# The last stage of three groups moved beside the last group's recurrence, and the recurrence's projection moved beside the next norm

## The diff under test

1. The last stage (norm, FK, FR, FV, output) of groups 0, 1 and 2 no longer runs right after their recurrence. The rows x1 of groups 0 and 1 are written to DRAM; group 2's stay in X.
2. It runs beside the last group's recurrence instead, in the order of groups 2, 0, 1 (`LAST`), in pieces that a table gives to the recurrence's steps (`AHEAD`): TensorE does the pieces of entry i before it sums step i. Group 2's norm and FK are done earlier still, among the last group's P1, P2 and P3.
3. At the border of groups 1 to 3, WO's four products stand between the transposes of the next mixes' norm, and VectorE adds, norms and mixes for the next group first; the sum with WO follows.
4. The deferred stage norms on ScalarE (`last_norm`), with a shift from GpSimd (`last_std`); the final sum of its first three groups is done by GpSimd (`last_add`). It uses buffers of attention weights that are no longer needed.
5. SyncE issues the WO piece before it waits for the recurrence's output, and the weights of FK, FR and FV are each waited for alone. In the MLP, ScalarE's decay copies stand between the single gelus, no longer after every fourth.

```diff
-W_MLP, W_POST, W_PRE = list(range(0, 8)), list(range(12, 16)), list(range(8, 12))
+LAST = [2, 0, 1, 3]
 def pieces_of(g):
-    return [*(W_MLP if g < NG else []), *(W_POST if g > 0 else []), *(W_PRE if g < NG else [])]
+    if g == NG:
+        return [(kind, k) for k in range(NG) for kind in (["wo"] if k == NG - 1 else []) + ["fk", "fr", "fv"]
+                if (kind, k) != ("fk", 0)]
+    return MLP_P + ([("wo", 0)] if g > 0 else []) + PRE_P[0:2] + ([("fk", 0)] if g == NG - 1 else []) + PRE_P[2:4]
+AHEAD = {0: [("fr", 0, 0), ("fr", 0, 1), ("fr", 0, 2), ("fr", 0, 3)], 1: [("fv", 0, 0), ("fv", 0, 1)],
+         2: [("fv", 0, 2), ("fv", 0, 3), ("ln", 1)], 4: [("fk", 1, 0), ("fk", 1, 1)], 5: [("fk", 1, 2), ("fk", 1, 3)],
...
+         RS: [("fv", 2, 0), ("fv", 2, 1), ("fv", 2, 2), ("fv", 2, 3)]}
...
+            def border(g):
...
+                w = weights(g, ("wo", 0))
+                pe.wait_ge(og_ready, g)
+                recurrence_out(g, w, 0)
+                recurrence_out(g, w, 1)
+                pre_cols(g, 0)
+                pre_cols(g, 1)
+                recurrence_out(g, w, 2)
+                pre_cols(g, 2)
+                pre_cols(g, 3)
+                recurrence_out(g, w, 3)
+                piece_done(g, ("wo", 0))
...
                 for i in range(RS):
+                    last_stage(p + 1, AHEAD.get(i, []))
                     pe.wait_ge(scan_step, p * RS + i + 1)
...
+            def last_std(k):
+                for b in range(GB):
+                    inv_std("post", k * GB + b + 1, b)
...
+            def last_add(k):
+                for b in range(GB):
+                    evacuated(pool, ("FV", k, b))
+                    nc.gpsimd.tensor_tensor(last_rows(k, b), last_rows(k, b), RR[b], ALU.add).then_inc(ffn_ready, 1)
...
+            def last_norm(k):
+                for b in range(GB):
+                    act.wait_ge(shift_ready, k * GB + b + 1)
...
+                    nc.scalar.activation(xf[b], last_rows(k, b), ACT.Identity, bias=shift[:, b:b + 1],
+                                         scale=rstd["post"][:, b:b + 1]).then_inc(xn_ready["post"], 1)
...
+                    for i in range(RS):
+                        if i > 0:
+                            decays_after(p, (i - 1) * UNITS, i * UNITS)
+                        if i == 0:
+                            last_gate(0)
+                        elif i in (2, 8):
+                            last_norm(1 if i == 2 else 2)
+                            last_cols(1 if i == 2 else 2)
+                        elif i in (4, 5, 10, 11):
+                            last_keys(1 if i < 8 else 2, 2 * (i % 2), 2 * (i % 2) + 2)
+                        elif i in (6, 7, 12, 13):
+                            last_gate(1 if i < 8 else 2, 2 * (i % 2), 2 * (i % 2) + 2)
...
+            def border(g):
+                mlp_add(g, 0)
+                mlp_add(g, 1)
+                pre_apply(g, 0)
+                mlp_add(g, 2)
+                pre_apply(g, 1)
+                if g > 0:
+                    recurrence_add(g - 1, 0)
...
+                    for i in range(RS):
+                        if i in (1, 7):
+                            last_stats(1 if i == 1 else 2)
+                        if i in (2, 3):
+                            last_out(0, 2 * (i % 2), 2 * (i % 2) + 2)
+                        elif i in (9, 10):
+                            last_out(1, 2 * ((i + 1) % 2), 2 * ((i + 1) % 2) + 2)
+                        if i in (4, 10):
+                            last_mixes(1 if i == 4 else 2)
+                        units(p, i * UNITS, (i + 1) * UNITS)
```

More of the change, by code:

```diff
@@ L139, in build @@
         rstd = {p: sb(f"rstd_{p}", [LQ, GB]) for p in PH}
+        shift = sb("shift", [LQ, GB])
         X = sb("X", [LQ, 2 * GB, D])
@@ L388, in step, with weights, piece_done, channels_out @@
                     denominators(n)
-            def weights(g, k):
-                at = PIECE0[g] + k
+            def weights(g, piece):
+                at = PIECES.index((g, piece))
                 pe.wait_ge(ring_in[at % SLOTS], (at // SLOTS + 1) * 16)
                 return ring[:, at % SLOTS, :, :]
-            def piece_done(g, k):
-                piece_over[PIECE0[g] + k] = (psum_ready, tiles.done)
-            def channels_out(names, w, src, blocks=None):
+            def piece_done(g, piece):
+                piece_over[PIECES.index((g, piece))] = (psum_ready, tiles.done)
+            def channels_out(names, w, src):
                 for e in range(E):
                     k = wide()
[L401 to L406, removed]
+                    closed(product(bank[k][:, 0:T], [(w[:, c, e * P:(e + 1) * P], src[:, c, :]) for c in range(E)]),
+                           names[e], k)
             def mlp(g):
@@ new lines, in mlp, with pre_cols, recurrence_out @@
+                        piece_done(g, ("pj", m))
+            def pre_cols(g, b):
+                pe.wait_ge(xn_ready["pre"], g * GB + b + 1)
+                k = wide()
+                rows_to_cols(k, xn_pre[b], ("LN", "pre", g, b))
+            def recurrence_out(g, w, b):
+                k = wide()
+                closed(product(bank[k][0:LQ, :], [(C[0][:, c, b * LQ:(b + 1) * LQ], w[:, c, :]) for c in range(E)]),
+                       ("WO", g - 1, b), k)
+            def border(g):
+                if g == 0:
+                    for b in range(GB):
+                        pre_cols(g, b)
+                    return
+                w = weights(g, ("wo", 0))
[9 more added lines that the diff above has]
+                piece_done(g, ("wo", 0))
@@ new lines, in last_keys @@
+            def last_keys(k, lo=0, hi=E):
+                for e in range(lo, hi):
+                    name = ("FK", k, e)
+                    if k > 0:
+                        ready(act, ("FV", k - 1, GB - 1))
+                    ready(act, name)
+                    nc.scalar.activation(KK[:, e, :], tile(name)[:, 0:T], ACT.Relu).then_inc(freed(name), 1)
+                for e in range(lo, hi):
+                    evacuated(act, ("FK", k, e))
+                    nc.scalar.activation(KK[:, e, :], KK[:, e, :], ACT.Square).then_inc(kk_ready, 1)
@@ L1133, in mix_block, with shift_and_mix @@
                     scalar=col(name, e), in1=XAs[:, e, :, :], op0=ALU.mult, op1=ALU.add)
-            def shift_and_mix(which, g, dst, name, done):
-                own.step(nc.vector.tensor_copy(XA[:, :, :, 0], shc[:, which, :, g * GB:(g + 1) * GB]))
+            def shift_and_mix(g):
+                own.step(nc.vector.tensor_copy(XA[:, :, :, 0], shc[:, 1, :, g * GB:(g + 1) * GB]))
                 own.settle()
```

451 lines of the change are left out of this document (261 added, 190 removed), and 3 rows, old and new, of the table AHEAD.

## The program it belongs to

```python
# layer 0, cross attention and MLP
x1 = x + cproj(softmax(q(ln(x)) k(ctx)) v(ctx))
h  = x1 + proj(gelu(fc(ln2(x1))))
# layer 1, a recurrence with data-dependent decay
xa = ln1(h);  sx = shift(xa) - xa                      # "the mixes"
xxx = tanh((xa + sx * maa_x) @ maa_w1)                 # W1
xk, xw, xv, xr, xg = xa + sx * (maa_stack + xxx @ maa_w2)
w = exp(-exp(time_decay + tanh(xw @ td_w1) @ td_w2))
r, k, v, g = xr @ Wr.T, xk @ Wk.T, xv @ Wv.T, silu(xg @ Wg.T)
s = k[:, None] * v[None, :] + w[:, None] * s           # 112 steps in time, 32 heads of 16x16
og = groupnorm(out) * gn_w + gn_b
x1 = h + (og * g) @ Wo.T                               # "WO"
xc = ln2(x1); sx2 = shift(xc) - xc                     # "the last stage", from here
rr = sigmoid((xc + sx2 * ffn_maa_r) @ Wfr.T)           # "FR"
kk = square(relu((xc + sx2 * ffn_maa_k) @ Wfk.T))      # "FK"
out = x1 + rr * (kk @ Wfv.T)                           # "FV"
```

## Where the time went without the edit

| | us |
|---|---|
| three runs | 2010.25, 2015.81, 2030.77 |
| median | 2015.81 |
| the profiled execution | 2021.98 |
| its span, first to last instruction | 2020.2 |
| TensorE busy (matmuls) | 1784.4 (88%) |
| VectorE busy | 1176.1 (58%) |
| ScalarE busy | 637.1 (32%) |
| GpSimd busy | 223.3 (11%) |
| mean granted TensorE clock | 0.92 |

### One profiled run, no edit

How to read it: one execution, slowest core, us unless ns; L and a number is a source line. 1 busy time by engine, 2 the same in 40 slices (tenths; PEclk the granted TensorE clock), 3 DMA queues, 4 the chain that set the end, 5 groups by cost and what they waited for, 6 DMA issues and landing times.

```text
span 2020.2 us, 18127 instructions
## 1 busy us (share of the span) xinstructions
PE 1784.4 (88%) x6760; PEld 883.8 (44%) x6760; DVE 1176.1 (58%) x1649; ACT 637.1 (32%) x1480; POOL 223.3 (11%) x317
## 2 busy tenths in 40 slices
PE   6999998999999979999999979989779889856447
PEld 3555443445554433455554433445434334422223
DVE  1233002339988853449988654279988633299951
ACT  2566211136652112246641131256621131101011
POOL 1010000122210010122110010221200101100000
PEclk9999998799999989899999988999979987967868
DMA  7000021151102122341102321430012312400011
GB/s 234 26 26 21 22 83 63 62 160 33 40 27 77 63 99 81 96 125 40 53 14 71 105 76 60 128 97 32 14 34 84 103 47 85 146 25 21 7 57 39
DMA packets 73608, 135.15 MB, mean 67 GB/s; under 512 B 16241, under 2 KB 26993, under 8 KB 73521
## 3 DMA queue, kind: packets, MB, share of 16 engines
q1 hardware_dynamic: 59808, 101.05, 15.6%
q0 software_dynamic: 10496, 29.34, 4.7%
q10 hardware_dynamic: 3216, 3.60, 0.6%
HBM read 111.95 MB, written 22.02 MB: 66 GB/s over the span
## 4 chain that ended last, share of the span: by engine, by line
PE 68%; DVE 19%; issue 5%; DMA 3%; ACT 2%; ACTq 1%; POOL 1%; SPq 0%; DVEq 0%; POOLq 0%
PE bank L270 48%; PE bank L433 10%; DVE C L1079 5%; PE bank L497 3%; DVE sm L1020 3%; DVE C L1069 2%; PE bank L312 2%; DMA ring<-in_stream 2%; DVE YB L1091 1%; PE bank L304 1%; DVE C L1083 1%; DMA s<-in_ctx 1%; PE bank L324 1%; ACT XA L809 1%; PE bank L511 1%
## 5 line engine op out<-in xcount | busy, mean ns | idle before, releaser
L270 PE MATMUL bank<-C,ring 128*128 128x448 f32 x640 | 265.2, 577 | 17.9 <-DVE C L1131 17.9
L1079 DVE TENSOR_TENSOR_SCAN C<-XA,C 128x896 f32<-128x896 f32 x112 | 222.6, 2022 | 27.5 <-ACT XA L843 27.5
L433 PE MATMUL bank<-ring,HT 128*112 128x512 f32 x512 | 222.3, 592 | 0.0
L1020 DVE CUSTOM_DVE_ANT_0 sm<-bank,maskb 112x375 f32<-112x375 f32 x256 | 124.0, 541 | 166.5 <-PE bank L304 166.5
L270 PE MATMUL bank<-ctx_t,Wk 128*128 128x375 f32 x512 | 194.3, 504 | 13.4 <-DMA Wk<-in_wk 11.0
L270 PE MATMUL bank<-SX,ring 128*128 128x448 f32 x512 | 196.8, 543 | 7.8 <-ACT SX L809 7.8
L270 PEld LDWEIGHTS bank<-C,ring 128*128 128x128 f32 x640 | 128.5, 203 | 153.5 <-issue 149.6
L270 PE MATMUL bank<-Wv,ctx_t 128*125 128x512 f32 x384 | 182.3, 600 | 0.4 <-ACT C L809 0.4
L270 PE MATMUL bank<-ring,C 128*112 128x512 f32 x256 | 129.5, 662 | 56.1 <-issue 43.6
L312 PEld LDWEIGHTS bank<-ident,sm 112*125 112x125 f32 x768 | 123.5, 192 | 122.5 <-ACT sm L824 59.1
L830 ACT ACTIVATE probT<-bank 125x336 f32<-125x336 f32 x256 | 114.0, 445 | 145.8 <-PE bank L312 143.4
(11 more groups left out here) (132 smaller groups left out, 2056.4 us busy)
## 6 DMA issues: line engine op xcount, KB each, us to landing
ring<-in_stream SPq DMA_DIRECT2D x64, 1024.0 KB, 5.5
ctx_t<-in_ctxT SPq DMA_DIRECT2D x16, 750.0 KB, 5.0
rkw_scratch<-HT POOLq DMA_DIRECT2D x48, 224.0 KB, 2.7
rkw<-rkw_scratch POOLq DMA_DIRECT2D x32, 224.0 KB, 3.1
HT<-in_x SPq DMA_DIRECT2D x16, 224.0 KB, 5.3
X<-in_x SPq DMA_DIRECT2D x16, 224.0 KB, 6.1
v_scratch<-HT POOLq DMA_DIRECT2D x16, 224.0 KB, 2.6
VB<-v_scratch SPq DMA_DIRECT2D x4, 896.0 KB, 7.1
```

The costliest lines, as they stand in the source:

```text
L270: last_ = nc.tensor.matmul(out_ap, pairs[k][0], pairs[k][1], start=(k == 0), stop=(k == len(pairs) - 1))
L433: last_ = nc.tensor.matmul(bank[SC[b]][0:LQ, :], HT[:, c, b * LQ:(b + 1) * LQ], w[:, c, :], start=(m == 0 and c == 0), stop=(m == 3 and c ...
L1020: nc.vector.tensor_tensor_reduce(out=sm[0:LQ, slot, :], in0=tile(name)[0:LQ, 0:LK], in1=maskb[:, n % 2, :], scale=-SCALE, scalar=3.0e38, o ...
L1079: own.step(nc.vector.tensor_tensor_scan(out=part, data0=wrep[:, i % 2, :], data1=part, initial=0.0, op0=ALU.mult, op1=ALU.add))
```

## Forecast, written ahead of the run

TensorE and its list order were taken to bound borders and mixes, VectorE the last recurrence. Terms -159 - 2 + 10 + 27 + 35 - 2 = -91 us gave 1931 from the profiled 2022; forecast 1928 us, range 1898 to 1968.

## Measured

The edit saved 5.4% of the run time.

| | before | after |
|---|---|---|
| median of the runs in one study | 2018.86 | 1910.08 (1905.38 to 1916.20) |
| ratio, 95% interval | | 0.9459 [0.9402, 0.9516] |
| the profiled execution, span | 2022.0, 2020.2 | 1916.2, 1914.3 |
| TensorE, VectorE, ScalarE, GpSimd busy | 1784, 1176, 637, 223 | 1749, 1166, 647, 271 |
| mean granted TensorE clock | 0.92 | 0.94 |

The change makes the kernel 5.4% faster. The forecast was 1928 us; the same ratio on the median of the front table gives 1907. Two further samples of the unaltered changed kernel came to 1906.21 (ratio 0.9393) and 1912.26 (0.9464). The sum of the forecast was made against one profiled execution: -91 us forecast, -105.8 measured.

What follows compares the result with a forecast made beforehand.

Steps and rivals of the forecast that it cites:

- three borders: Borders of groups 1 to 3, from first WO product to end of W1B: 27 instead of 80 us each, 159 us less.
- group 0's border: Only interleaving of sums, statistics and norm, where VectorE waited 4.3 us for ScalarE: 2 us less, bounds 0 and 4.3.
- clock of the mixes, groups 1 and 2: W1B to P4: without the dense FR and FV block leading in, 5 us slower in each group, +10; bounds 0 and 8.4 each.
- group 2's norm and FK in the last mixes: Last group's mixes: P2 17 us behind P1, 14 more than before, plus FK's 12.0 to 14 us; +27, bounds 20 and 32.
- last recurrence: Last group's recurrence: VectorE's added work 28.5 us, 3 us waiting for FV, 3 to 4 for slow matmuls; +35 us.
- end, with norm and gate: After the last recurrence: the 5.3 us weight wait before FR goes, norming four sequences first costs about 3.5; net -2 us.
- Rival 3: At the borders, hand-overs add their waits in series: 45 us a border, +54 us, 1982 us; chance 0.05.
- rival 5: The moved work is worth nothing, as TensorE has the same products and is 88% busy: about 2015 us; chance 0.02.
- rival 1: TensorE's clock stays low in the last recurrence: +56 to +65 instead of +35, 1950 to 1958 us; chance 0.13.
- rival 2: TensorE's clock at 1.2 GHz throughout the last recurrence: +140 instead of +35, mixes also slower, 2040 us; chance 0.03.
- rival 4: ScalarE's list couples the engines: ten last-recurrence steps could each cost a 3.4 us product, +34, 1962 us; chance 0.07.

Runs made afterwards that it cites:

- the twelve runs above: The follow-up measurements in three studies: the changed kernel unaltered (1906.21 and 1912.26 us) and variants of it, from 1842.65 us (last stage left out) to 1938.74 us (WO first).
- the three edits: The changed kernel with, each alone: deferred sums on VectorE 1911.50 us; group 2's norm and FK later 1900.66; values loaded early 1904.27; all together 1884.79 and 1886.96.

## Review

### Why the prediction was right

| step | forecast | in the profiled execution |
|---|---|---|
| three borders | -159 | -161.4 |
| group 0's border | -2 | -3.2 |
| clock of the mixes, groups 1 and 2 | +10 | +3.3 |
| group 2's norm and FK in the last mixes | +27 | +19.7 |
| last recurrence | +35 | +38.9 |
| end, with norm and gate | -2 | -2.6 |
| sum | -91 | -105.3 |

The other 0.5 us of the measured -105.8 is the balance of what lies between these stretches: from P4 to the next WO 1.1 us less in each of two groups, 0.9 less in the first group's mixes, 0.8 more ahead of the last recurrence, and 1.7 more in the first group's MLP, whose first product took 13.96 us instead of 12.26. Group 0's border is read from the end of the last MLP product to the end of W1B, 22.5 us before and 19.4 after.

In the main the mechanism was right: the borders lost what was forecast, and the price was paid where it was looked for. The step on the clock of the mixes was not borne out, and the last recurrence came near its term by luck, as told below.

**Borders.** The earlier trace rows gave 239.6 us, the new ones take 78.2 together. The forecast of 27 us for each was right to 1.4 us. The experiment with WO first shows that it was not the only order possible: without the interleaving a border is 31.7 to 32.3. Rival 3, 45 us a border, is out, and rival 5 with it.

**Clock of the mixes.** Groups 1 and 2 went from 78.75 and 75.4 us to 83.0 and 74.5. The step was that the dense FR and FV block leading into the mixes keeps them fast, and that its absence would cost 5 us in each of groups 1 and 2. The runs give it no support. In the twelve runs above and the two first traces, 15 of 56 groups had the slow form, counted by the first full product of each group (a group can change its form on the way: with the last stage left out, group 2 began at 12.2 us and took 27.2 us for P3 and P4 instead of 24.3). It was four times group 0, four times group 1, twice group 2 and five times group 3. Groups 1 and 2 had lost the dense block in 13 of these traces and were still fast in 20 of 26 cases, and group 3 of the kernel before was slow right behind its dense block. So the block neither guarantees the fast form nor does its absence bring the slow one. Whether it makes the slow form rarer can't be told, since there is only one trace of the kernel before. Three samples of the changed kernel had two slow groups, none and none, and no experiment here found what decides it. In the pair of the forecast, before had it in groups 0 and 3, after in groups 0 and 1.

**The last mixes.** P2's start was forecast as 17 us behind P1 and is 16.7, FK as 12.0 to 14 us and is 12.2. The total came out 7 lower than +27 because the stretch of before was in the slow form (83.8 us at 0.84) and that of after not; against a fast one of before (75.4 us, group 2) it is +28.0. I had written that group 3 "has the slow form already", which took a state of one execution for a property of the group. Together with the previous step this accounts for 14 of the 15 us between forecast and measurement. That part of the distance comes from the forms that the two profiled executions happened to have.

**The last recurrence.** The +35 came close to +38.9 by luck: two terms were off in opposite directions. With GpSimd's sums narrowed to one column it takes 166.9 us, so VectorE's added work and the waits for TensorE cost 30.6 us, of which 5.1 are waits; forecast were 28.5 + 3 + 3.5 = 35. GpSimd's sums cost 8.3 us more; the forecast took none, within bounds of 0 and 13. This is the term that was mis-sized.

It could have been read from the kernel before, in another row than the scan's of the earlier trace rows. Twelve of GpSimd's residual adds (112x512) run beside a recurrence there, and beside each of them one VectorE instruction took 1.1 us longer: nine times the copy of 16 columns (1.25 us instead of 0.17), three times a norm (1.6 instead of 0.5). The first of them, on VectorE in the kernel before, with GpSimd's add from 446.69 to 449.73:

```profile
446.59 2.00 DVE L1069 TENSOR_TENSOR C<-VB,rkw 128x1776 f32<-128x1776 f32 x1
448.51 1.26 DVE L1072 COPY C<-s 128x16 f32<-128x16 f32 x1
```

The scan of the earlier trace rows could not show this: each of these adds had ended before the next scan began. Eight sums at 1.1 us are 8.8, what the narrowed sums gave back. One collision in the timeline of the changed kernel, on VectorE:

```profile
1741.70 3.87 DVE L1299 COPY Wk<-shc 128x16 f32<-128x16 f32 x1
```

and on GpSimd:

```profile
1740.59 4.93 POOL L776 TENSOR_TENSOR sm<-sm,ctx_t 112x512 f32<-112x512 f32 x4
```

The copy starts inside the first of GpSimd's four sums and ends 0.05 us after the last (1745.57 against 1745.52): it stood still until they were done. The Trainium skill (SBUF — State Buffer, the section on SBUF's two separate sides) describes this as an exclusive lock on a port pair that VectorE and GpSimd share, held for a whole instruction while the other blocks. This trace agrees that the copy was blocked, but through four instructions in a row and not through one. For scans it does not agree: one that had started 1.2 us before a sum took 3.09 us, the next 3.02, instead of 2.0, and the two sums beside them 2.92 and 2.99 instead of 1.27, so both engines moved on in turn. The rule of the Trainium skill that stood in the prediction (GPSIMD Engine Reference, Key points) said that such instructions contend; the 8.3 us bear it out, at less than the full 13.

**Clock in the recurrence.** 0.90, above the 0.82 at which rival 1 would decide, and VectorE waited for no decay copy, so rivals 1, 2 and 4 are out. With more work in TensorE's list the granted clock rose from 0.71 to 0.90. By the rule of the Trainium skill weighed for rival 1 (TensorE: Matmul & The Clock Gate, the section on queue-depth cycling) the clock would swing between its levels. The trace agrees that it does: it was 0.50 from 1747.39 to 1750.89 and from 1761.39 to 1764.89, right behind waits of 3.6 and 4.3 us for VectorE, and 1.00 from 1694.89 to 1743.89, where TensorE was busy throughout. But it does not bear out the conclusion that rival 1 would be the likelier: TensorE idled only 27 of 175 us, and its mean clock was 0.90.

**End.** The wait of 5.3 us went as forecast, and the norm of all four sequences ahead of the first column cost 3.3 us (forecast 3.5). From FK on the gain is 7.6 us, so 2.3 more than the wait, and group norm and gate took 1.7 more (34.7 us, with the last deferred FV beside them), neither of them forecast; these two nearly cancel.

### What to carry to other kernels

Work of the busiest engine that stands on the path while another engine is the bound elsewhere can be moved there, and the price is to be counted on the bound engine of the new place and in the order of every list that it enters: here 39 us in the recurrence and 20 in the last mixes (28 against the same form) for 161 us of borders. Before calling work on GpSimd free, look at every kind of instruction that runs beside it in the trace, not only at the most frequent one, or narrow it and compare durations; by the traces, moving eight sums back onto the bound engine made the recurrence 4 us shorter, and moving a mix behind the work that it held up made the last mixes 15 us shorter. And when a stretch appears in two lengths in one trace, treat it as a state of that execution and cost a change against the like state.

### What the runs showed of the hardware that was not expected

- GpSimd sums of 112x512 add 8 to 10 us to VectorE's 160 us of work: a copy of 128x16 took 3.87 us instead of 0.17, scans of 128x896 had a mean of 2270 ns instead of 2007 in one buffer's steps. The price was 1.1 us for each sum, in the kernel before too.
- The mixes run in one of two forms, with full products of 12.2 or 13.8 us at a granted clock of 1.00 or 0.89, and which one a group gets changes from execution to execution of one program. It is worth some 8 us a group and may explain part of the spread of the runs (some 17 us for this kernel), which is as large as the largest of the three edits' separate gains. What sets it stays open.
- Starting a VectorE-bound stretch 8.6 us earlier ended it 3 us earlier by the traces, because a product of TensorE that used to lie ahead of it then lay inside.
